# Gated delta-rule attention with FFN: key norm moved into per-token columns, half-precision pairs for queries and solutions, identity blocks by DMA, and a new order on every engine

## What was changed

- The keys are no longer normalized and turned a second time. They are split into high and low halves as they come out of the convolution, together with the queries; the squared norm goes into the columns that scale beta (`key_columns`), the norm into the values (`values_turned`).
- The cross products are scaled by a column for each value head and so kept and split in four pieces (`cross_kept`, `cross_low`); the scaled copy of the first solution is gone.
- The first solution stays as two half-precision parts: what was `ub` and the correction `du`, so the identity product that added them on TensorE is gone. The output products take these pairs and pairs of the masked key-query block (`queries_split`, `queries_rest`) in place of float32 operands.
- The identity parts of `inv` and `invT` are written by DMA from a stored block; the engines write half of each.
- The norm guards move from VectorE to GpSimd.
- The calls in `body` stand in a new order on all engines; z gates and the last level's right half move by one pass.

```diff
 def corrected(c, s):
-    m(bS[c][:], ident16[:], ub[c], stop=False)
     ...
-            ins = m(bS[c][:, c_:c_ + P], invT[:, ring(s), g * 4 + c * PV + p_], rd[c][:, c_:c_ + P], start=False)
+            ins = m(bS[c][:, c_:c_ + P], invT[:, ring(s), g * 4 + c * PV + p_], rd[c][:, c_:c_ + P])
+def output_pairs(c, s):
+    for g in range(BG):
+        for p_ in range(PV):
+            c_ = (g * PV + p_) * P
+            ins = split_product(bS[0][:, c_:c_ + P], [[pt16[:, ring(s), a, g * 4 + c * PV + p_] for a in range(2)]],
+                                [[b_[:, c_:c_ + P] for b_ in (ub[c], du[c])]])
 def first_output(s):
-            ins = m(bS[0][:, c_:c_ + P], pt[:, ring(s), g * 4 + p_], u0[:, c_:c_ + P])
+    output_pairs(0, s).then_inc(sig("o0_ps"), 1)
 def state_pairs(bk, i, s):
-        ins = split_product(bk[:, g * C:g * C + C], [[kx16[:, ring(s), a, g, i] for a in range(2)]],
-                            [[us16[:, a, g * C:g * C + C] for a in range(2)]])
+            ins = split_product(bk[:, c_:c_ + P], [[kxs[ring(s)][a][:, g, p_, i] for a in range(2)]],
+                                [[b_[:, c_:c_ + P] for b_ in (ub[0], du[0])]])
-def turn_normed(s):
-    need(pe, "kn", N(s) * 4 + 4)
-    for t in range(TL):
-        ins = tr(bB[1][:, t * P:t * P + P], kn[:, ring(s), t], ident[:])
 # GpSimd
-def queries_low(s):
-    gp.tensor_tensor(q16[:, 1]..., cc[:, 1], q16[:, 0]..., ALU.subtract)
-def scaled_low(s):
-    gp.tensor_tensor(us16[:, 1], us, us16[:, 0], ALU.subtract)
+def pairs_low(s):
+    gp.tensor_tensor(kq16[:, 1]..., cc[:, 0:2], kq16[:, 0]..., ALU.subtract)
+def queries_rest(s):
+    gp.tensor_tensor(pt16[:, ring(s), 1], pt_raw, pt16[:, ring(s), 0], ALU.subtract)
 def key_norm(s):
-    gp.tensor_tensor(rn[:], n2m[:, blk(s), 0], mhalf[:, 0:TL], ALU.pow)
+    gp.tensor_scalar(n2g[:], n2[:, blk(s), 0], EPS_K2 * KQ_SCALE ** 2, None, ALU.max)
+    gp.tensor_tensor(ri[:], n2g[:], mhalf[:, 0:TL], ALU.pow)
+    gp.tensor_tensor(rn[:], n2g[:], ri[:], ALU.mult)
+    gp.tensor_tensor(rk2[:], ri[:], ri[:], ALU.mult)
+def key_columns(s):
+    kc = cols[:, BETA:BSUF + 1:BSUF - BETA, ts, head_cols(s)]
+    gp.tensor_tensor(kc, kc, rk2[:].unsqueeze(1).unsqueeze(3).broadcast_to([P, 2, TL, PV]), ALU.mult)
 def first_inverse(s):
-    gp.tensor_tensor(invT[:, ring(s)], maskT1[:].unsqueeze(1).broadcast_to([P, U, P]), a1[:, ring(s)], ALU.mult)
+    gp.tensor_tensor(odds(invT[:, ring(s)]), ..., odds(a1[:, ring(s)]), ALU.mult)
 # ScalarE
-def keys_normed(s): ...
-def keys_turned(s): ...
-def queries_high(s): ...
-def inverse_odds(s): ...
-def first_scaled(s): ...
-def scaled_high(s): ...
+def pairs_high(s):
+    A(kq16[:, 0].rearrange("p i t s -> p i (t s)"), cc[:, 0:2], ACT.Copy)
+def queries_split(s):
+    A(pt16[:, ring(s), 0], pt_raw, ACT.Copy)
 def cross_kept(s):
-    A(kx16[:, ring(s), 0]..., grid(bB[1]), ACT.Copy, scale=1.0 / KQ_SCALE)
+    for g in range(BG):
+        for p_ in range(PV):
+            ins = A(kxs[ring(s)][0][:, g, p_]..., bB[1][:, g * 2 * P:(g + 1) * 2 * P],
+                    ACT.Copy, scale=col(BSUF, s, 2 * g, p_))
-def values_turned(p_, s):
-    A(v[:, ring(s), :, p_], grid(bB[p_]), ACT.Copy)
+def values_turned(h, s):
+    for i in range(2):
+        t = 2 * h + i
+        ins = A(v[:, ring(s), t]..., bB[h][:, i * 2 * P:(i + 1) * 2 * P], ACT.Copy, scale=rn[:, t:t + 1])
 # VectorE
-def guarded_keys(s): ...
-def guarded_queries(s): ...
-def keys_low(s): ...
 def cross_low(s):
-    V.scalar_tensor_tensor(kx16[:, ring(s), 1]..., grid(bB[1]), 1.0 / KQ_SCALE, ...)
+    for g in range(BG):
+        for p_ in range(PV):
+            hi, lo = (kxs[ring(s)][a][:, g, p_].rearrange("p i s -> p (i s)") for a in range(2))
+            ins = V.scalar_tensor_tensor(lo, bB[1][:, g * 2 * P:(g + 1) * 2 * P], col(BSUF, s, 2 * g, p_), hi,
+                                         ALU.mult, ALU.subtract)
 # SyncE, ahead of every step
+def load_inverse(n):
+    need(sp, "row_ps", (n - 1) * NL)
+    sp.dma_start(inv[:, n % 2], ident_store).then_inc(sig(f"iv_in_{n % 2}"), 16)
+def load_turned_inverse(n):
+    need(sp, "u1_ps", n - 1)
+    sp.dma_start(invT[:, n % 2], ident_store).then_inc(sig(f"it_in_{n % 2}"), 16)
 # the order of VectorE's pass, at its start and end
 def body(s0, s1, s2, s3):
+    z_gate(0, s2)
+    decayed_queries(s1)
+    z_gate(1, s2)
+    first_inverse(s1)
     convolve(0, 1, s0)
     ...
-    guarded_queries(s0)
     decayed_keys(s0)
-    z_gate(0, s1)
-    decayed_queries(s0)
-    base_rest(0, s1)
-    z_gate(1, s1)
-    first_inverse(s0)
 # the order of GpSimd's pass
 def body(s0, s1, s2, s3):
     unit_system(s1)
-    output_scale(s3)
     first_inverse(s1)
-    scaled_low(s2)
-    scaled_output(s3)
-    queries_low(s0)
-    rest_half(s2)
-    split_weights(s0)
     low_half(s1)
-    masked_beta(s0)
-    values_half(s1)
-    key_norm(s0)
-    decay_beta(s0)
-    gate_output(s2)
+    output_scale(s3)
+    scaled_output(s3)
+    pairs_low(s0)
+    rest_half(s2)
+    key_norm(s0)
+    queries_rest(s1)
+    values_half(s1)
+    key_columns(s0)
+    masked_beta(s0)
+    decay_beta(s0)
+    gate_output(s2)
+    split_weights(s0)
```

More of the change, by code:

```diff
@@ L100, in adaln_deltanet_ffn @@
         n2 = sb("n2", [P, 4, 2, TL])
-        n2m = sb("n2m", [P, 4, 2, TL])
         sq = sb("sq", [P, 2, TL, P])
         rn = sb("rn", [P, TL])
[L104 to L108, removed]
+        kn = sb("kn", [P, 1024])
+        kq16 = sb("kq16", [P, 2, 2, TL, P], F16)
+        k16, q16 = kq16[:, :, 0], kq16[:, :, 1]
+        rk2 = sb("rk2", [P, TL])
+        ri = sb("ri", [P, TL])
+        n2g = sb("n2g", [P, TL])
+        n2q = sb("n2q", [P, TL])
+        kx_sb = sb("kx_sb", [P, 3, 2 * U * P // 2], F16)
         v = sb("v", [P, 2, TL, PV, P])
@@ L128, in adaln_deltanet_ffn @@
         sol = sb("sol", [P, 6, BG * PV * P])
-        us, u0, rr, u1, qs = (sol[:, i] for i in (0, 1, 3, 4, 5))
+        rr, qs = sol[:, 3], sol[:, 5]
+        du = [sol[:, 0].bitcast(F16)[:, c * BG * PV * P:(c + 1) * BG * PV * P] for c in range(CH)]
+        kxs = [[b_.rearrange("p (g v i s) -> p g v i s", g=BG, v=PV, s=P) for b_ in pair]
+               for pair in ((kx_sb[:, 0], kx_sb[:, 1]), (kx_sb[:, 2], sol[:, 4].bitcast(F16)))]
+        pt_raw = kn[:].rearrange("p (u s) -> p u s", s=P)
+        pt16 = pt[:].rearrange("p r u s -> p (r u s)").bitcast(F16).rearrange("p (r a u s) -> p r a u s", r=2, a=2, s=P)
         o = sb("o", [P, TL, PV, P])
@@ L343, in _ @@
             load_rank(1)
+            sp.wait_ge(sig("yl_ready"), U)
+            sp.dma_start(ident_store, yl[:, 0]).then_inc(sig("gate_dma"), 16)
+            sp.wait_ge(sig("gate_dma"), 48)
+            load_inverse(0)
             for n in range(2, STEPS):
+                load_turned_inverse(n - 2)
                 load_rank(n)
+                load_inverse(n - 1)
                 if n == 2:
@@ L349, in _ @@
                     sp.dma_start(gate_store, gate_rows.rearrange("p h c -> p (h c)")).then_inc(sig("gate_dma"), 16)
-                if n % NB == 0 and n // NB + 1 < NK:
+                if n % NB == 1 and n > 1 and n // NB + 1 < NK:
                     load_weights(n // NB + 1, n // NB + 1)
+            load_turned_inverse(STEPS - 2)
+            load_inverse(STEPS - 1)
+            load_turned_inverse(STEPS - 1)
             sp.wait_ge(sig("w_lo"), NK * 4)
@@ new lines, in key_norm @@
+                need(pool, "kg", n * 4 + 2)
+                need(pool, "vv", n * 2)
+                gp.tensor_tensor(rn[:], n2g[:], ri[:], ALU.mult).then_inc(sig("kg"), 1)
+                gp.tensor_tensor(rk2[:], ri[:], ri[:], ALU.mult).then_inc(sig("kg"), 1)
+            def key_columns(s):
+                n = N(s)
+                need(pool, "kg", n * 4 + 4)
+                if n < 2:
+                    pool.wait_ge(sig("cols_ready"), COLS_READY * (n + 1))
+                ts = slice(blk(s) * TL, blk(s) * TL + TL)
+                kc = cols[:, BETA:BSUF + 1:BSUF - BETA, ts, head_cols(s)]
+                gp.tensor_tensor(kc, kc, rk2[:].unsqueeze(1).unsqueeze(3).broadcast_to([P, 2, TL, PV]),
+                                 ALU.mult).then_inc(sig("kc"), 1)
@@ L650, in body @@
                         hidden_rstd(j)
+                if s2:
+                    gate_output(s2)
+                if s0:
+                    split_weights(s0)
+                if s1 and (not s0):
                     hidden_low(0)
                     hidden_low(1)
-                if s2:
-                    gate_output(s2)
             def last_bodies(s0, s1, s2, s3):
@@ L874, in key_cross, with turn_values @@
                 ins.then_inc(sig("kx_ps"), 1)
[L876 to L879, removed]
+            def turn_values(h, s):
+                need(pe, "conv2", N(s) * 3 + 3)
+                need(pe, "conv3", N(s) * 3 + 3)
+                for t in range(2 * h, 2 * h + 2):
+                    for p_ in range(PV):
+                        c_ = ((t % 2) * PV + p_) * P
```

(90 more changed lines are left out.)

327 lines of the change are left out of this document (119 added, 208 removed).

## The program it belongs to

```python
q = _l2norm(qkv_c[..., :QD].reshape(Bq, Tq, NK, DK))
k = _l2norm(qkv_c[..., QD:2 * QD].reshape(Bq, Tq, NK, DK))
v = qkv_c[..., 2 * QD:].reshape(Bq, Tq, NK, P, DV)

def step(S, inp):
    q_t, k_t, v_t, b_t, d_t = inp
    Sk = jnp.einsum('bhi,bhipj->bhpj', k_t, S)
    dv = b_t[..., None] * (v_t - Sk)
    upd = jnp.einsum('bhi,bhpj->bhipj', k_t, dv)
    S = S * d_t[:, :, None, :, None] + upd
    o = jnp.einsum('bhi,bhipj->bhpj', q_t, S)
    return (S, o)
...
rms = jax.lax.rsqrt(jnp.mean(out * out, axis=-1, keepdims=True) + EPS_RMS)
out = out * rms * norm_w
out = out.reshape(Bq, Tq, VD) * jax.nn.silu(z)
y = jnp.einsum('btd,cd->btc', out, W_out)
```

## The kernel as it stood

| what | value |
|---|---|
| median of 3 runs | 1954.26 us (1952.68 to 1954.62) |
| profiled execution | 1953.7 us, span 1952.0 us |
| busy: TensorE, VectorE, ScalarE, GpSimd | 1892.3, 1794.6, 1724.4, 1444.3 us (97, 92, 88, 74%) |
| one step, TensorE's first identity product at 953.36 us to the next one at 979.81 us | 26.45 us |
| VectorE, mean of one: query guard, key guard, key remainder, cross remainder | 876, 160, 692, 680 ns |
| VectorE, mean of one 128x128 operation from PSUM (`second_rest` form) | 343 ns |
| ScalarE, mean of one: normed keys (x4 a step), turned keys, inverse odds | 455, 648, 794 ns |
| ScalarE, mean of one: scaled solution (x4 a step), its high half, query high half | 368, 663, 629 ns |
| ScalarE, mean of one: cross kept, values turned, 1024-wide half-precision copy | 629, 622, 1089 ns |
| GpSimd, mean of one: query remainder, solution remainder, turned inverse, 1024-wide remainder | 1160, 1165, 2129, 2145 ns |
| chain that ended last | POOL 45%; issue 23%; DVE 12%; PE 10%; ACT 9% |

### Profiler output for the unedited kernel

One profiled execution on the slowest core, in us unless ns is written; L12 is line 12 of the kernel. 1 busy time (PEld: TensorE's weight loads), 2 busy tenths in 40 slices (PEclk: granted clock), 3 DMA queues, 4 the chain that ended last, 5 costly groups with the idle time before them and its releaser, 6 DMA issues.

```text
span 1952.0 us, 62169 instructions
## 1 busy us (share of the span) xinstructions
PE 1892.3 (97%) x23622; PEld 1564.1 (80%) x23622; DVE 1794.6 (92%) x2907; ACT 1724.4 (88%) x3527; POOL 1444.3 (74%) x1083
## 2 busy tenths in 40 slices
PE   7699999999999999999999999999999999997999
PEld 6478888888888888888888888888888888876788
DVE  7789999999999999999999999999999999985987
ACT  7589999999999999999999999999999999985332
POOL 5467887887787878787878787787878887774452
PEclk9799999999999999999999999999999999998999
DMA  3000000000000000000000000000000000012000
GB/s 121 13 16 11 3 25 3 25 2 25 3 25 3 25 2 11 16 3 25 3 25 3 25 3 24 3 25 3 6 22 3 24 3 3 24 38 83 26 15 22
DMA packets 18008, 35.92 MB, mean 18 GB/s; under 512 B 5804, under 2 KB 14508, under 8 KB 15412
## 3 DMA queue, kind: packets, MB, share of 16 engines
q1 hardware_dynamic: 17716, 31.95, 4.8%
HBM read 29.30 MB, written 2.64 MB: 16 GB/s over the span
## 4 chain that ended last, share of the span: by engine, by line
POOL 45%; issue 23%; DVE 12%; PE 10%; ACT 9%; POOLq 1%; DVEq 0%; DMA 0%; ACTq 0%; SPq 0%
PE bank L686 9%; POOL a_lo L535 7%; POOL invT L572 7%; POOL go L556 6%; POOL b_le L510 6%; POOL osc L546 5%; POOL q L488 4%; DVE ae L1943 4%; POOL w L481 3%; POOL rn L500 3%; ACT kn L1427 3%; DVE n2m L1924 3%; DVE y_acc L2038 2%; POOL solv L580 2%; ACT inv L1479 2%
## 5 line engine op out<-in xcount | busy, mean ns | idle before, releaser
L1904 DVE SCALAR_TENSOR_TENSOR cc<-bank,wc,cc 128x510 f32<-128x510 f32 (+2 forms) x768 | 551.7, 739 | 7.8 <-ACT cc L1394 0.8
L686 PE MATMUL bank<-h,w 128*128 128x512 f16 (+1 forms) x1920 | 424.5, 362 | 2.7 <-issue 2.5
L686 PEld LDWEIGHTS bank<-h,w 128*128 128x128 f16 x1920 | 173.5, 99 | 134.8 <-issue 8.0
L1484 ACT ACTIVATE invT<-bank 128x512 f16<-128x512 f32 x384 | 245.0, 638 | 6.1 <-PE bank L686 4.6
L1972 DVE TENSOR_TENSOR yl<-bank,mask 128x512 f16<-128x512 f32 x320 | 218.2, 682 | 4.4 <-PE bank L686 4.4
L1479 ACT ACTIVATE inv<-bank 128x512 f16<-128x512 f32 x320 | 207.7, 649 | 9.8 <-PE bank L686 9.8
L1394 ACT ACTIVATE cc<-bank,wc 128x512 f32<-128x512 f32 x256 | 177.7, 694 | 15.8 <-PE bank L686 14.8
L686 PE MATMUL bank<-w,h 128*128 128x256 f16 x1536 | 190.7, 275 | 0.0
L686 PE MATMUL bank<-w,goT 128*128 128x256 f16 x1536 | 188.6, 272 | 0.0
L686 PEld LDWEIGHTS bank<-inv,a 128*128 128x128 f16 x3072 | 136.7, 98 | 52.1 <-ACT inv L1479 6.3
L500 POOL TENSOR_TENSOR rn<-n2m,mhalf 128x4 f32<-128x4 f32 x64 | 64.5, 1008 | 131.7 <-DVE n2m L1917 131.7
(11 more groups left out here) (236 smaller groups left out, 5606.6 us busy)
## 6 DMA issues: line engine op xcount, KB each, us to landing
w_raw<-in_wh SPq DMA_DIRECT2D x15, 1032.0 KB, 4.8
out<-sol SPq DMA_DIRECT2D x16, 128.0 KB, 1.7
v<-in_x SPq DMA_DIRECT2D x3, 512.0 KB, 3.7
moving<-rank_store SPq DMA_DIRECT2D x64, 8.0 KB
standing<-rank_store SPq DMA_DIRECT2D x64, 8.0 KB
w_raw<-in_wgate SPq DMA_DIRECT2D x1, 1024.0 KB, 5.0
cc<-in_wup SPq DMA_DIRECT2D x1, 1024.0 KB, 4.7
pt<-gate_store SPq DMA_DIRECT2D x2, 512.0 KB, 4.2
```

The lines of the kernel that those rows point to most:

```text
L686: return mm(o_, l_, r_, start=start, stop=stop, skip_group_check=True)
L1484: A(rights(invT[:, ring(s)], l), halves(bL[1], l), ACT.Copy).then_inc(sig("xt_ready"), 1)
L1904: V.scalar_tensor_tensor(dst, src, wc[:, par(s), i, 3 - j:4 - j], dst, ALU.mult, ALU.add).then_inc(sig(f"conv{i}"), 1)
```

## On the chip

Faster: a run takes 2.5% less time than it did.

The kernel after took 1903.93 us (median of 4 runs, 1901.99 to 1904.61) against 1953.47 us of the kernel before beside it: ratio 0.9745, 95% interval 0.9728 to 0.9762, so 49.5 us faster. The forecast was 1886 us with a range of 1862 to 1932.

A forecast was written before the change was run, and what follows sets the result against it. The prediction took TensorE to bound the steady part: 1.32 us less per step, 84 us over 64 steps, with 16 us of it lost to waits, gives 1954 - 68 = 1886 us, range 1862 to 1932.

The forecast's parts named there:

- TensorE bounds the kernel, 1.32 us leave it, 84 us over 64 steps: Steady part: TensorE, busy 199.86 of 200 us, sets the 26.45 us step; removing 1.32 us of its work saves 84 us.
- VectorE 25.2 us, less the two guards and the key remainder, 1.73 us: VectorE's load per step: 25.2 us, less 1.73, plus about 1.1 for the fourfold cross remainder, gives 24.6, under TensorE's 25.1.
- ScalarE 25.5 us: ScalarE's load per step: 25.5 us, less about 1.5, gives 24, so it fits under TensorE's new step of 25.1 us.
- 0.25 us a step lost to waits: Allowance for waits on VectorE and GpSimd: 0.25 us per step of TensorE's gain is lost, 16 us in all.
- TensorE's 25.1: The new step length in us that TensorE was to set, with the other engines' loads fitting under it.
- GpSimd now also stands between: Mid-step, GpSimd comes between ScalarE's split and the key products; its load goes from 21.1 to about 23 us per step.
- the identity loads move little: The identity loads run a step ahead and were expected to change the time little; no size given.

## Afterwards

### Why the prediction was right in direction and range, and wrong in its reason

The forecast was 1886 us (1862 to 1932), faster with a chance of 0.85. The kernel took 1903.9 against 1953.5 us, 49.5 us less, where 68 were forecast. That the time fell into the range is in part luck. The forecast gave the whole gain to TensorE's work, and that work taken away alone left the kernel at 1940.8 us, outside the range. The change held two other edits that the forecast counted only as room on VectorE, and most of the gain hangs on them.

**The main cause.** A stretch of VectorE's pass whose length GpSimd fixed held the step of the kernel before. A guard is a `tensor_scalar` of 128x4 elements that keeps the squared norms off zero. VectorE's guard of the keys took 0.16 us and released three operations on GpSimd, one behind another: a power of 1.0 us, the decayed beta of 2.4 and the gated output of 2.4 us. VectorE meanwhile had about 4.3 us of work, and then a second guard of the same size, for the queries. This one did not end before GpSimd's gated output ended: at 976.14 and 976.12 us in the kernel before, at 967.68 and 967.65 with TensorE and ScalarE relieved, at 969.35 and 969.32 with the norm taken off the keys. The decayed keys, from which the step's triangular systems are made, stood behind it. From key guard to decayed keys this made 6.05 us, and 6.04 to 6.30 us whatever was taken from TensorE and ScalarE.

The change moves both guards to GpSimd itself and takes the norm off the keys, so that stretch is gone, beside TensorE's work. With TensorE relieved by 1.40 us a step and the norm taken off the keys, the kernel before took 1943.0 us, 9 less than the 1951.9 beside it. With only the query guard called behind the decayed keys as well, it took 1906.9 us, 45 less, which is most of the change's 49.5. So the last 36 us are shown to hang on the place of the guard.

They are not shown to hang on it alone. With TensorE relieved and the norm still on the keys the guard was held only 0.26 us a step (424 against 160 ns), and VectorE waited 0.94 us for ScalarE's half of the normed keys, which the same key guard releases by way of GpSimd's power. By these rows moving the guard alone could give some 17 us there at most, an estimate, so it seems that both had to go; that run was not made. Whether moving the guard gives anything with TensorE's work left as it was, was not tried either.

**"TensorE bounds the kernel, 1.32 us leave it, 84 us over 64 steps."** The 1.32 us were about right: twelve half-precision output products took 0.68 us for the 0.94 of the float ones, the identity products and the transposes are gone, and by the usual distances between starts TensorE's products fell from 25.5 to 24.2 us a step. The step from there to the time is the one that failed. With 1.40 us a step of TensorE work taken away alone, the kernel before took 1940.8 us, 13 us less and not 90. The 99.9% did not mean that TensorE never waited. About 0.9 us a step of 26.46, an estimate from the same distances, stood in short gaps that the listed durations cover: at 966.89 us in the kernel before the products behind a group that needs 0.23 us started only after 0.38 us, with no idle time listed, and with the relief the same distance was 0.60 us and the profile put the wait down to VectorE.

**"VectorE 25.2 us, less the two guards and the key remainder, 1.73 us."** The query guard's 876 ns were read as work. All but 160 of them were a wait that the profile books as busy time: the same operation takes 160 ns where GpSimd runs nothing. Its mean went to 424 ns with TensorE relieved, 1206 with ScalarE relieved, 735 with both and 1733 with TensorE relieved and the norm off the keys. The forecast so took off as work what was a wait, and it took the 1.3 us between 25.2 and 26.45 as room. Of the 6.05 us from key guard to decayed keys in the kernel before, 0.9 us were idle waits and 0.7 us the guard's hidden one; the stretch kept its length whatever TensorE and ScalarE had to do.

**"ScalarE 25.5 us", less about 1.5.** ScalarE held nothing: with 1.4 us a step of its work gone the kernel before took 1954.0 us, and with TensorE's relief too 1940.1, the same as with TensorE's alone.

**"0.25 us a step lost to waits."** This term was mis-sized: the mean step after is 25.81 us where TensorE's 25.1 were to be reached, 0.7 us. No single engine's work was found to hold it. With the identity products made again in the kernel after (0.42 us a step of TensorE) it took 1916.8 us, 13 more and not 27; with 1.8 us less on GpSimd 1903.7, none; with 1.2 us less on VectorE 1897.1, 7 less. TensorE's gap for ScalarE's turned values, 0.5 us a step, could not be had by making them earlier: 1919.9 us, 16 more, as TensorE then waited for GpSimd's copy of the next right side. TensorE's and VectorE's work each count in part (0.19 us of 0.42 and 0.11 of 1.2 in the step); which chain of waits sets the step after stays open.

**"GpSimd now also stands between" and "the identity loads move little".** GpSimd went from 80% to 90% busy in the steady part, and its extra 2 us a step fell mostly into waits it had before. It did hold TensorE in one place that the forecast does not name: in every fourth step, where the weights change, TensorE waited 0.36 us for GpSimd's weight remainder, which the new order puts last in GpSimd's pass. Those steps took 26.0 us and the others 25.74, about 4 us over the 16 of them. That the wait is the cause of the longer step was not tried. The 256 KB identity blocks landed 2.6 us after issue, DMA went from 13 to 33 GB/s, and no wait on them stands in the list of waits from 400 to 1400 us.

The Trainium skill, "SBUF — State Buffer", section "Who interferes with whom", has a rule that bears on the guard: `tensor_scalar` is one of the operations that can enter a mode which takes the port pair that VectorE shares with GpSimd, and whoever issues first keeps the pair for its whole instruction. By that rule the guard waits for the GpSimd operation under way, and the trace agrees: the two ends lie 0.01 to 0.04 us apart in 38 steps each of five kernels, and the guard takes 0.16 us when it stands clear of GpSimd's work. That the ports are the reason is the rule's account; the runs show the wait, not what it is for.

### What to carry to other kernels

Compare the durations of one operation within a profile: where a tiny one is listed at several times its length elsewhere (876 against 160 ns for 128x4), look at what GpSimd ended at that moment, before its busy time is counted as work; then move it behind what the next step waits for, or to GpSimd. An engine listed at 99.9% need not set the time, and need not be free of waits: relief of 1.40 us a step on TensorE gave 13 us of 90. Compare the distance between starts with the same operation's shortest one to see the gaps. A loop of waits whose parts sum to the step is no proof either: taking 1.8 us a step from such a loop gave nothing.

### What the runs showed of the hardware

- A VectorE `tensor_scalar` of 128x4 float32 elements, SBUF to SBUF, took until the end of the GpSimd operation under way, up to 1.73 us for 0.16 us, and the profile shows this as busy time of VectorE with no wait. VectorE operations with one operand in PSUM ran beside the same GpSimd operation in their usual 0.68 to 0.69 us.
- VectorE with two SBUF operands and GpSimd were both slower side by side: the key remainder taken from `cc` and `k16`, both in SBUF, took 0.83 us where the form with a PSUM operand took 0.69, and the gated output beside it on GpSimd took 2.80 us and not 2.37. The same section of the Trainium skill says that a VectorE instruction with two SBUF inputs contends with a GpSimd instruction that reads SBUF, which the trace agrees with.
- Twelve half-precision products of 128 columns in place of four float32 ones took 0.68 us for 0.94, at a granted clock of 1.00.
- The listed duration of a TensorE product covers short waits: four products listed at 0.39 us started their successor after 0.23 us unhindered and after 0.38 us elsewhere, and both count as fully busy.
